# A pre-norm decoder layer with a mixture of experts: the last scatters of the attention part, the depth of the expert pipeline and the tail are rearranged together

**Profile.** One profiled execution on the slowest core, in us unless ns is written; L12 is line 12 of the kernel. 1 busy time (PEld: TensorE's weight loads), 2 busy tenths in 40 slices (PEclk: granted clock), 3 DMA queues, 4 the chain that ended last, 5 costly groups with the idle time before them and its releaser, 6 DMA issues.

```text
span 646.1 us, 22061 instructions
## 1 busy us (share of the span) xinstructions
PE 555.5 (86%) x7748; PEld 410.8 (64%) x7750; DVE 399.4 (62%) x1351; ACT 336.5 (52%) x869; POOL 334.8 (52%) x461
## 2 busy tenths in 40 slices
PE   4548899899999999999899997998877999999791
PEld 1224656556576666566666775677877999999530
DVE  3375778576677767758667564465666555555275
ACT  1113656466576566566666663354644455555243
POOL 4322735353353683773744655447646444444375
PEclk9687999899999999999999997598998899999996
DMA  3440323214158251060210331012213222221292
GB/s 104 140 138 9 89 73 100 67 55 138 31 183 250 65 168 60 15 196 31 77 51 31 111 88 43 14 44 72 80 54 93 67 70 66 54 58 55 68 261 82
DMA packets 74434, 55.73 MB, mean 86 GB/s; under 512 B 9024, under 2 KB 70981, under 8 KB 74338
## 3 DMA queue, kind: packets, MB, share of 16 engines
q1 hardware_dynamic: 69954, 45.92, 25.4%
q0 software_dynamic: 4384, 8.53, 4.0%
HBM read 33.62 MB, written 19.23 MB: 82 GB/s over the span
## 4 chain that ended last, share of the span: by engine, by line
PE 54%; DVE 20%; issue 9%; POOL 6%; ACT 3%; DMA 3%; SPq 2%; DVEq 2%; POOLq 0%; ACTq 0%
DVE nmp L1205 7%; PE AV L775 7%; PE S L949 7%; PE AV L874 5%; PE ST L743 5%; PE W L819 5%; PE SM L800 3%; PE AV L965 3%; PE SM L965 3%; PE ST L749 3%; PE S L711 2%; DVEq L1484 2%; DVE onorm L1216 1%; PE SM L788 1%; POOL routed L1665 1%
## 5 line engine op out<-in xcount | busy, mean ns | idle before, releaser
L1205 DVE TENSOR_REDUCE nmp<-S 128x4 bf16<-128x512 f32 (+1 forms) x256 | 142.2, 578 | 70.1 <-PE S L711 70.1
L1017 ACT ACTIVATE prob<-ST 128x512 f32<-128x512 f32 (+1 forms) x256 | 138.3, 591 | 73.0 <-PE ST L749 72.7
L1131 ACT ACTIVATE va<-S,b1s 128x128 f32<-128x128 f32 x288 | 82.2, 369 | 77.7 <-PE S L949 76.9
L1730 POOL DMA_INDIRECT expert_out<-va,ks x72 | 71.0, 986 | 72.2 <-DVE va L1511 62.9
L743 PE MATMUL ST<-nmt,onesr 32*77 32x128 bf16 (+1 forms) x1024 | 76.5, 224 | 15.8 <-DVE nmp L1205 12.2
L949 PE MATMUL S<-va 128*128 128x128 f32 x576 | 82.0, 287 | 8.8 <-DVE va L1499 8.6
L743 PEld LDWEIGHTS ST<-nmt,onesr 32*77 32x77 bf16 (+1 forms) x1024 | 55.3, 105 | 49.7 <-issue 45.0
L775 PE MATMUL AV<-prob,va 77*32 77x128 f32 (+1 forms) x2048 | 85.5, 286 | 0.0
L949 PEld LDWEIGHTS S<-va 128*128 128x128 f32 x576 | 73.1, 199 | 14.0 <-DVE va L1499 13.7
L1665 POOL DMA_INDIRECT routed<-pay,dest x64 | 66.0, 1031 | 17.8 <-issue 17.2
L874 PE MATMUL AV<-onesr,idb 128*128 128x256 bf16 x435 | 72.5, 285 | 0.0
(11 more groups left out here) (226 smaller groups left out, 1142.0 us busy)
## 6 DMA issues: line engine op xcount, KB each, us to landing
ks<-routed SPq DMA_DIRECT2D x72, 65.0 KB, 1.8
qs<-q_parts SPq DMA_DIRECT2D x32, 128.0 KB
ks<-k_parts SPq DMA_DIRECT2D x32, 128.0 KB, 2.7
q2s<-q_parts SPq DMA_DIRECT2D x32, 128.0 KB
k2s<-k_parts SPq DMA_DIRECT2D x32, 77.0 KB
xin<-x SPq DMA_DIRECT2D x8, 256.0 KB, 3.2
q_parts<-rpart SPq DMA_DIRECT2D x8, 256.0 KB
k_parts<-rpart SPq DMA_DIRECT2D x8, 256.0 KB, 3.4
```

What stands on the lines that cost most here:

```text
L1017: act.activation(prob[0:st.keys, j, :], ST[j % 2][0:st.keys, :], ACT.Exp, scale=SCALE).then_inc(s_exp, 1)
L1131: last = act.activation(ht[:, k, q, :], S[k][:, q * P:(q + 1) * P], ACT.Gelu, bias=b1s[:, bass.ds(b + q, 1)])
L1205: V.tensor_reduce(nmp[:, st.at % 2, row_tile(p), 0:NB], S[p % 2][:, 0:NB * st.keys].rearrange("p (b k) -> p b k", b=NB), AX.X, ALU.max, ne ...
L1730: pool.indirect_dma_start(out=expert_out, out_offset=bass.IndirectOffsetOnAxis(ap=xr[:, c % ROUND, D + 1:D + 2].bitcast(U32), axis=0), in_ ...
```

**Timings so far.**

| what | value |
|---|---|
| median of 3 runs | 647.62 us (645.97 to 648.56) |
| profiled execution: its own time | 647.97 us |
| its span, mean granted clock | 646.1 us, 0.941 of full |
| busy: PE, PEld, DVE, ACT, POOL | 555.5, 410.8, 399.4, 336.5, 334.8 us |
| attention part | to 440 us |
| 72 expert tiles, first product to last | 440.47 to 606.03 us |
| tail | 606 to 646 us |

**Computes.**

```python
x = x + attn(layernorm(x))             # 16 heads of 8, rotary q and k
x = x + xattn(layernorm(x), ctx)       # 77 keys from ctx
x = x + ffn(layernorm(x))
def ffn(x):
    logits = x @ Wg + bg                             # 8 experts
    top2, idx = top_k(logits, 2); scores = softmax(top2)
    combine = sum_k scores[k] * onehot(idx[k])
    y_e = gelu(x @ W1[e] + b1[e]) @ W2[e] + b2[e]    # hidden width 512
    out = sum_e combine[e] * y_e
    return layernorm_with_gamma_beta(x + out)
```

**Patch.** One: `LATE` goes from 51 to 43, so that group 3 is late too. Every group's scatters go two to a step, one sequence a step, `dest` has two buffers, and the semaphore of the scatters is one for each sequence. POOL adds beta for groups 0 to 2 alone; DVE adds it for the other five behind expert turns 22 to 30.

Two: PE's turn c holds the first product of c+1, the turning of c+3, and the second product of c-1, with four buffers of `xt` and `ht`. The second bias goes into the second product's sum in PSUM, as one more bf16 matmul per tile (rows 0, 32 and 64 of `b2c` hold the three parts of the bias). POOL makes `b2c` in attention steps 6 to 13, with seven instructions on 128x1024 elements. DVE's turn has one instruction on the product in place of two. The eight DMAs that end a region stand one behind each load of the fourth round. The table work of groups 6 and 7 is spread over more turns, their scatters go one in every second turn, and the last gate's exponential is a power on POOL.

Three: two of the tail's loads go to ACT's queue, PE does 20 dense products ahead of its sums, POOL multiplies with gamma for chunks 1 and 3 alone, and the last chunk goes out in two halves.

```diff
-LATE = 51
+LATE = 43
 EARLY = 5
+BETA = 3
...
-        if g < EARLY:
+        if g < BETA:
             job(last + 5, "beta", g)
...
-                    n = i * TOPK + k
-                    at, place = (chosen + 1 + n // 3, n % 3) if last >= LATE else (chosen + 1 + i, k)
-                    job(at, ("scatter", place), (g, i, k))
+                    job(chosen + 1 + i, ("scatter", k), (g, i, k))
...
+            def end_region(e):
...
-            for e in range(E):
-                c = sp.value_load(countsi[0:1, e:e + 1], min_val=0, max_val=NTOK)
-                sp.dma_start(routed[bass.ds(c + e * REGION, P), :], filler[:, :]).then_inc(s_fill, 16)
-            load_next(3)
+            load_next(3, end_region)
...
-                if has(0):
-                    n, k = m * ROUND + c, c % 2
+                if has(-1):
+                    n, k = m * ROUND + c - 1, (c - 1) % 2
...
+                    o = (AV, SM)[k][:, 0:D]
+                    mm(o, three_ones[0:96, :], b2c[0:96, bass.ds(e, D)], start=True, stop=False)
                     for q in range(HC):
...
-                    V.tensor_tensor(ys[:, k, :], (AV, SM)[k][:, 0:D], b2row[:, bass.ds(e, D)], ALU.add).then_inc(s_ys, 1)
+                    V.tensor_scalar(yw[:, (c - 1) % 4, :], (AV, SM)[k][:, 0:D], xr[:, r, D:D + 1], None, ALU.mult).then_inc(s_yw, 1)
...
+        ON_POOL = (1, 3)
+        LAST = CHUNKS - 1
...
+            def bias_part(n):
...
+                if n in (1, 4, 7):
+                    G.tensor_copy(b2c[:, :], b2row).then_inc(s_b2c, 1)
+                if n in (2, 5):
+                    G.tensor_scalar(b2gone, b2c[:, :], below[:, :] if n == 2 else idf[:, 64:65], None, ALU.mult).then_inc(s_b2c, 1)
+                if n in (3, 6):
+                    G.tensor_tensor(b2row, b2row, b2gone, ALU.subtract).then_inc(s_b2c, 1)
...
-                for i in range(2):
-                for k in range(TOPK):
-                    scatter(NG - 2, i, k)
...
-                if i in (0, 1, 2, 3):
-                    scatter(NG - 2, 2 + i // 2, i % 2)
-                if 12 <= i < 20:
-                    scatter(NG - 1, (i - 12) // 2, i % 2)
+                if 1 <= i < 12 and i % 2:
+                    n = 2 + i // 2
+                    scatter(NG - 2, n // 2, n % 2)
+                if 13 <= i < 29 and i % 2:
+                    n = (i - 13) // 2
+                    scatter(NG - 1, n // 2, n % 2)
```

More of the change, by code:

```diff
@@ L431, in decoder_layer @@
         s_hot = sem("s_hot")
-        s_scat = sem("s_scat")
+        s_scat = [[sem(f"s_scat{r}{i}") for i in range(GS)] for r in range(2)]
+        s_filler = sem("s_filler")
         s_out = sem("s_out")
@@ L445, in near, with wait_scattered @@
             return STEPS[st.at + n] if 0 <= st.at + n < NS else None
-        def scat_count(g):
-            return 16 * (GS * TOPK * (g + 1) + 1)
+        def wait_scattered(eng, g, seqs=range(GS)):
+            for i in seqs:
+                eng.wait_ge(s_scat[g % 2][i], 16 * TOPK * (g // 2 + 1))
         def wait_alone(eng, s, value):
@@ L457, in expert_turns @@
         def expert_turns(eng, turn, between):
-            for i in range(-2, NA - ROUND + 1):
+            for i in range(-3, NA - ROUND + 1):
                 if i <= ROUND:
@@ L678, in _, with store @@
                 for k in range(TOPK):
[L679 to L682, removed]
-                sp.wait_ge(s_fin, n + 1)
-                sp.dma_start(out_rows[:, n * FC:(n + 1) * FC, :],
-                             x2all[:, n * FC * D:(n + 1) * FC * D].rearrange("p (s d) -> p s d", d=D)).then_inc(s_out, 16)
-            sp.wait_ge(s_out, 16 * CHUNKS)
+                    if not (k and n < FIRST_Y2):
+                        load_y2(sp, n, k)
+            def store(first, seqs):
+                sp.dma_start(out_rows[:, first:first + seqs, :],
+                             x2all[:, first * D:(first + seqs) * D].rearrange("p (s d) -> p s d", d=D)).then_inc(s_out, 16)
+            for n in range(LAST):
+                sp.wait_ge(s_fin, n + 1)
+                store(n * FC, FC)
+            sp.wait_ge(s_fin, LAST + 1)
+            store(LAST * FC, FC // 2)
+            sp.wait_ge(s_fin, LAST + 2)
+            store(LAST * FC + FC // 2, FC // 2)
+            sp.wait_ge(s_out, 16 * (CHUNKS + 1))
         @block.tensor
@@ L975, in between @@
                     projected(STEPS[-1])
+                if i == 4:
+                    work("x3t", NG - 1)
                 if i == 5:
-                    work("x3t", NG - 1)
-                if i == 7:
                     work("log", NG - 1)
-                if i == 10:
+                if i == 9:
                     work("pos", NG - 1)
                     work("cnt", NG - 1)
+            pe.wait_ge(s_b2c, B2C)
             expert_turns(pe, turn, between)
@@ L994, in _ @@
                 tokens_of(n)
+            pe.wait_ge(s_yw, NT)
+            dense(20, W[0][:, :])
             for n in range(CHUNKS):
@@ L1127, in turn @@
                     act.wait_ge(s_h, n + 1)
-                    if has(-1):
-                        act.wait_ge(s_y, n - 1)
+                    if has(-3):
+                        act.wait_ge(s_y, n - 3)
                     for q in range(HC):
-                        last = act.activation(ht[:, k, q, :], S[k][:, q * P:(q + 1) * P], ACT.Gelu,
+                        last = act.activation(ht[:, (c + 1) % 4, q, :], S[k][:, q * P:(q + 1) * P], ACT.Gelu,
                                               bias=b1s[:, bass.ds(b + q, 1)])
@@ L1135, in between @@
             def between(i):
-                if i == -1:
+                if i == -2:
                     rows_out(STEPS[-1])
-                if i == 5:
+                if i == 4:
                     work("x3t", NG - 1)
-                if i == 8:
-                    gate(NG - 1)
             expert_turns(act, turn, between)
+            for k in range(4):
+                act.wait_ge(s_sc[k], 16 * NT // 4)
+            for n in range(FIRST_Y2):
+                load_y2(act, n, 1)
             for i in range(SEQS):
@@ L1699, in step @@
                     add_beta(g)
-                scatters(n, 2)
                 if n >= LATE:
```

229 lines of the change are left out of this document (142 added, 87 removed).

**Forecast.** PE is busy most, so time can fall only where it stands still or runs at a lower clock. 647.97 - 14.5 (late steps) - 9 (experts) - 2.5 (tail) = 622.0 us, range 612 to 636, without rivals 614 to 628.

**After the run.** Run time went down by 2.8%.

The change makes the kernel faster: 629.93 us median of 4 runs (626.26 to 631.22) where it was 648.09 (645.97 to 648.97); the ratio is 0.9715 (0.9668 to 0.9763). Beside the experiments it came out again as 0.9717 (0.9686 to 0.9748). Medians and ranges are over all executions; the ratios leave out those that took over 1.5% more than the fastest of their kernel, at a lower granted clock. The forecast was 622, in a range of 612 to 636; its own range, without the rivals, was 614 to 628. The profiled execution has a span of 629.4 us, 16.7 less than before. Two marks divide it: ACT's `ots` of the last step, and the end of the last tile's second product.

The account below looks back on a forecast made before the run.

Parts of the forecast that it names:

- two of the signs that were to make the prediction wrong: Anywhere behind 320 us a window at half clock, or in the loop PE waiting for a loaded tile.
- the seam: Handover from attention to experts; nothing expected of the first eight tiles, which start from an empty pipeline and await the table.
- Three rivals: Clock falling at group 6 (630, 0.2), slot ring giving no expert gain (631, 0.08), bias parts costing (mostly 631, 0.08).
- The late steps: End of attention: no stall at group 5, 16.4 us gained, 1.9 lost to a new group 6 stall; -14.5.
- The rival with a fall of the clock there: At group 6's x3t the clock falls, steps 62 and 63 nearly double, +8, so 630; chance 0.2.
- the terms of 1.29 and 1.30: Ahead of step 55's norm POOL loses two scatters (1.29 each) and an addition of beta (1.30), 3.9 us in all.
- The experts: Expert tiles: turns of 1.985 us with fewer waits between; -9, bounds -4 and -14.
- the bias product: One more matmul in each expert turn, put at 0.085 us (bounds 0.06 and 0.11), adding 6.1 over 72 turns.
- the ring of eight slots: Expert rival: tile n+8 needs tile n's slot; no gain at 8.1 us, 631, chance 0.08; slow side 0.04.
- The bias parts: Attention steps: seven POOL instructions, 18.2 us in all, hidden behind POOL's waits for DVE's statistics; 0.
- The 9 us of the rival: DVE stops for half of the 18.2 us of POOL's bias instructions, giving 631; bias rivals' chance 0.08, mostly at 631.
- The tail: After the experts: gamma on DVE in halves, halved last sum, fewer DVE stops, dense products hidden; -2.5, bounds -0.5 and -4.

Follow-up runs that it names:

- e1: Changed kernel with LATE back at 51, late groups' scatters three to a step, POOL adding beta for five groups: 643.73 us, ratio 0.9929 to the kernel before.
- e10: Changed kernel with only the late groups' scatters packed three to a step again, additions of beta left as changed: 641.94 us, ratio 0.9880 to the kernel before.
- e5: Changed kernel with PE turning a tile two ahead in place of three: 622.63 us, ratio 0.9607 to the kernel before.
- e3: Changed kernel with ten dense products ahead of the first tile and DVE's last softmax division one turn later: 628.26 us, ratio 0.9697 to the kernel before.
- e4: Changed kernel with all tail loads on SP's queue and the last chunk stored in one: 628.77 us, ratio 0.9695 to the kernel before.
- e7: Changed kernel with all tail loads on one queue and without the 20 dense products: 629.05 us, ratio 0.9714 to the kernel before.
- e6: Changed kernel with SP reading a tile's row number ahead of its wait for the slot: 625.83 us, ratio 0.9661 to the kernel before.
- e2: Changed kernel without the second bias's product, so that bias is left out of the result: 627.76 us, ratio 0.9674 to the kernel before.

**Why the prediction was right, and where it was off.**

The total lies in the range of 612 to 636, but two of the three parts missed, and two of the signs that were to make the prediction wrong did come: half clock behind 320 us, for 10 us at the seam, and a wait of PE for a loaded tile in the loop, 0.65. From first product to last it is 161.0 (427.79 to 588.77), not about 156. Three rivals stood at 630 or 631, so the median of 629.93 alone could not tell them from each other; the windows and the experiments do.

**The late steps: right, with some luck in the size.** -15.1 against -14.5. No wait for group 5, the full clock, and a wait of 0.83 for group 6 where 1.8 was worked out (bounds 1.0 to 2.6): group 5's count began at 400.26 where 401.2 was worked out, and PE came a little later. The rival with a fall of the clock there did not come. Two errors offset each other: from the mark of step 58 to that of 62 the gain is 15.6, not 16.4, since steps 59 to 61 took 4.8 to 5.0 each where 4.6 was put; and from there to the last mark 0.95 are lost, not 1.9. e1 shows that the part's price is 14, by another way, and e10 that the terms of 1.29 and 1.30 add up as written.

**The experts: mis-sized, -2.1 for -9.** The -2.1 are two numbers of opposite sign: the stream became 7.5 shorter, 2.0 of which are the turn that moved to its front, and that front, from the last mark to tile 0's second product, became 5.35 longer. Of the 6.9 that are missing, 3.3 lie at the seam, some 1.4 are the bias product, and the rest, some 2, is about what PE's waits for tiles add up to (2.7).

The step that failed first is the choice among the rivals: the ring of eight slots was priced at 6.1 us against an allowance of 6.85, and given 0.08. The allowance was right, but 6.1 came from one quiet tile. The longest ring behind which PE waited, from DVE's product to PE's turning of the tile eight later:

```profile
488.79 0.35 DVE L1562 TENSOR_SCALAR va<-SM,ks 128x128 f32<-128x128 f32 x1 [0.71 <-PE SM L1006]
...
496.92 0.33 PE L991 MATMUL W<-idf,ks 128*128 128x128 f32 x1 [0.88 <-DMA ks<-routed]
```

It is 8.1: POOL's other scatter stood between, and the scatter took 2.94 and the load 2.32. In the loop it is 7.5 once (544.98 to 552.50), where POOL's scatter began 2.45 behind the product in place of 1.19; why is not shown. The forecast should have priced the ring by such tiles. But the rival was not right as it stood either: it had 2.3 for every tile and a kernel that stands at 631 because the experts gain nothing. A turn stays 2.01 where nothing waits, PE waited for four tiles, and the stream did gain. That the median is near 631 is luck, the sum of ring and seam. With the ring relieved (e5), the stretch from the last mark to the last tile falls by 167.83 - 158.53 = 9.3, near the forecast's 9; 2.0 of the way there lie at the seam, so this agreement is in part chance too.

The second step that failed is the seam, for which nothing was put ("of the first eight tiles I expect nothing"). PE began on the first tile 3.20 us after its load's issue (425.23 on 422.03; before 1.88, 438.72 on 436.84), the clock fell for longer, and tile 0 came 3.3 late beyond the turn that the new order takes. e3 recovers 1.9 of this with the clock held and a division moved.

The third is small: the bias product adds 0.105 to a turn (2.005 for 1.90), near the upper bound of 0.06 to 0.11, not the 0.085 taken: 72 x 0.02 = 1.4 us.

**The bias parts: right.** Two of the seven, by POOL's timeline:

```profile
105.36 2.85 POOL L1706 TENSOR_SCALAR x2all<-b2c,below 128x1024 f32<-128x1024 bf16 x1
...
110.64 2.35 POOL L1708 TENSOR_TENSOR x2all<-x2all 128x1024 f32<-128x1024 f32 x1
```

With three casts of 1.03 they sum to 13.5 us (18.2 were put). POOL's wait for DVE's statistics in 60 to 140 us fell from 20.4 to 13.2, DVE was busy for 56.3 us in both kernels, and the steps' marks moved by 0.2 at most. The 9 us of the rival did not come. They follow from the rule of the Trainium skill, "SBUF — State Buffer" (Terms), that the loser of the port pair shared by DVE and GpSimd stops fully. In the tail the trace agrees with it again: a DVE instruction on 128x4 took 1.16 beside POOL's gamma, where others of its kind took 0.17 to 0.19.

**The tail: +0.6 for -2.5.** First sum to last addition went from 29.5 to 27.8, 1.7 where 2 to 3 were reckoned. The steps that failed are two terms put at nothing: the first sum came 1.2 later behind its load, and the end 1.0 later behind the last addition. The dense products, taken as hidden, set the first sum as soon as the loads no longer do (e4); without them the clock can fall (e7). What makes the end later stays open.

**What to carry to other kernels.**

A deeper pipeline on one engine takes its distance from somewhere: write down the whole ring through the buffer (last use, scatter, issue, landing, first use) for the busiest stretch and price it by the slowest turn, since a margin under 1 us in 7 did not last. Once a ring binds, half a microsecond on a queue engine can be worth as much as a product less on the busiest one (4.5 in e6, 2.7 in e2, with intervals that overlap). And where one engine runs nearly without gaps, look at each place where it will stand after the change, seams between stages too.

**What the runs showed of the hardware that was not expected.**

- The clock did not answer to the length of a wait alone: PE stood 3.29 us ahead of the tail's sums before the change and 3.46 in e7; the first kept the full clock, the second ran at half. In the late steps the clock fell in or behind waits of 2.36 (e10), 3.06 and 3.51 (e1) and 3.53 (before), and held at 0.83.
- Nearly the same wait in step 58 was followed by 27 us at 0.52 before the change (3.53) and by 3.4 us of half clock in e1 (3.51); there 27 us of it began in a later wait of 3.06.
- From the last addition to the program's end it was 3.8, 4.8 and 6.65 us in kernels whose last store moved the same bytes or fewer.
